# First edge pass: one slot-word copy for each message, behind that message's own scatter

**Trace summary.** The page is one execution under the profiler, slowest core; times in us unless marked ns, Lnnn a source line. Parts: engine busy times, 40 slices in busy tenths (PEclk is TensorE's granted clock), DMA queues, the critical chain, the costliest instruction groups (busy, mean ns, idle before and its releaser), DMA issues.

```text
span 1760.8 us, 34245 instructions
## 1 busy us (share of the span) xinstructions
PE 1421.0 (81%) x9211; PEld 1290.5 (73%) x9211; DVE 1162.9 (66%) x2506; ACT 992.2 (56%) x1866; POOL 627.6 (36%) x577
## 2 busy tenths in 40 slices
PE   5233079995388888888888859999589999999998
PEld 3233069994388888888888848888467799999998
DVE  5866977876776767767667766666555555555555
ACT  1323056673377777777777724444436566666665
POOL 0470812224377777777777730000200100111100
PEclk9655579997699999999999979999769999999999
DMA  7850284363466666666666669885100000000002
GB/s 224 304 177 0 64 302 159 123 213 100 150 201 198 201 189 199 203 187 200 199 193 200 194 246 341 298 299 199 56 0 1 19 1 19 19 18 18 1 0 73
DMA packets 115744, 254.64 MB, mean 145 GB/s; under 512 B 26655, under 2 KB 63132, under 8 KB 109262
## 3 DMA queue, kind: packets, MB, share of 16 engines
q1 hardware_dynamic: 88960, 189.72, 33.9%
q0 software_dynamic: 26704, 63.96, 10.0%
HBM read 157.08 MB, written 98.21 MB: 145 GB/s over the span
## 4 chain that ended last, share of the span: by engine, by line
PE 63%; DVE 19%; issue 7%; ACT 5%; DMA 3%; POOL 1%; DVEq 1%; SPq 0%; ACTq 0%; POOLq 0%
PE psum L569 42%; PE psum L1185 6%; DVE msgs L1999 6%; PE psum L1114 2%; DVE xws L1984 2%; ACT eh L1491 2%; DVE stats L1624 2%; DVE xn L1635 2%; PE psum L1169 1%; DVE runs L1760 1%; PE psum L1168 1%; PE psum L1189 1%; PE psum L1188 1%; PE psum L970 1%; PE psum L981 1%
## 5 line engine op out<-in xcount | busy, mean ns | idle before, releaser
L933 POOL DMA_INDIRECT msg_d<-msgs x416 | 424.4, 1020 | 159.3 <-DVE msgs L1999 94.0
L569 PE MATMUL psum<-wf2s,eh 128*128 128x256 f32 x2496 | 374.1, 286 | 82.8 <-DVE xws L1984 82.6
L569 PEld LDWEIGHTS psum<-wf2s,eh 128*128 128x128 f32 x2496 | 326.8, 191 | 104.0 <-DVE msgs L1999 95.0
L2130 DVE TENSOR_TENSOR h<-h_full,h 128x500 fp32r<-128x500 f32 (+1 forms) x224 | 152.6, 685 | 181.2 <-ACT h L1603 181.2
L1498 ACT ACTIVATE ends_x<-psum 128x256 f32<-128x256 f32 x416 | 161.8, 389 | 142.6 <-PE psum L1169 138.2
L1603 ACT ACTIVATE h_full<-psum,shf,scl 128x500 f32<-128x500 f32 (+1 forms) x224 | 163.0, 728 | 126.0 <-PE psum L569 124.6
L949 POOL CAST dw<-dw_full 128x1536 fp32r<-128x1536 f32 x8 | 13.0, 1629 | 591.8 <-PE psum L569 364.2
L1999 DVE TENSOR_TENSOR msgs<-psum,ends_x 128x256 f32<-128x256 f32 x416 | 174.3, 419 | 63.4 <-ACT ends_x L1498 62.8
L1989 DVE TENSOR_TENSOR eh<-eh_full,eh 128x512 fp32r<-128x512 f32 x208 | 144.1, 693 | 79.7 <-ACT eh L1491 75.0
L1603 ACT ACTIVATE h<-psum,shf,scl 128x500 fp32r<-128x500 f32 (+1 forms) x224 | 162.4, 725 | 0.0
L569 PEld LDWEIGHTS psum<-dw,h 128*125 128x125 f32 x1200 | 149.6, 186 | 12.7 <-DVE x_sb L2151 7.4
(11 more groups left out here) (249 smaller groups left out, 2546.6 us busy)
## 6 DMA issues: line engine op xcount, KB each, us to landing
half_in<-msg_d SPq DMA_DIRECT2D x50, 1161.0 KB
drow<-in_dst SPq DMA_DIRECT2D x104, 256.0 KB
w_full<-in_w SPq DMA_DIRECT2D x16, 1024.0 KB, 5.8
xw<-xn_d SPq DMA_DIRECT2D x208, 64.0 KB
msg_d<-zeros SPq DMA_DIRECT2D x25, 387.0 KB, 11.5
att3s<-att_high_d SPq DMA_DIRECT2D x208, 40.0 KB
msg_d<-msgs POOLq DMA_INDIRECT x416
rbf_full<-in_rbf_t SPq DMA_DIRECT2D x5, 832.0 KB, 13.2
```

The costliest lines, as they stand in the source:

```text
L569: ins = pe.matmul(dst, l[i], r[j], start=first and at == 0, stop=last and at == n - 1)
L933: pool.indirect_dma_start(msg_d, bass.IndirectOffsetOnAxis(ap=msgs[b][:, t, D + 1:MSG_ROW].bitcast(I32), axis=0), msgs[b][:, t, :], None, ...
L2130: dve.tensor_tensor(dst[1][:, o, 0:m], h_full[layer][o][:, 0:m], dst[0][:, o, 0:m].bitcast(F32), ALU.subtract).then_inc(low, 1)
```

**Starting point.**

| what | value |
|---|---|
| median of 3 runs | 1763.14 us (1761.89 to 1764.01) |
| profiled execution | 1762.54 us, span 1760.8 us |
| busy over the span | PE 1421.0 us (81%), DVE 1162.9 (66%), ACT 992.2 (56%), POOL 627.6 (36%) |
| messages (L1999, DVE), x416 | 174.3 us busy, 419 ns each, from 471.0 to 1019.0 us |
| slot copies (L1995, DVE), x104 | 158 / 160 / 406 ns (min, median, max) |
| scatters (L933, POOL), x416 | 424.4 us busy, 1020 ns each, mostly started 1.28 us apart |
| first messages of four chunks | start at 607.59, 612.76, 618.03 and 623.20 us |

**Computes.**

```python
row, col = (edge_index[0], edge_index[1])
filt = jax.nn.silu(rbf @ Wf1 + bf1) @ Wf2 + bf2
msg = x[col] * filt
agg = jax.ops.segment_sum(msg, row, num_segments=x.shape[0])
```

**Change tried.** The copy of the slot words, one operation for the four messages of a chunk after waits for four scatters, becomes four operations, one for each message, each after a wait for the one scatter that last used that part of the buffer. The first stands where the old copy stood, the others each directly behind the message before.

```diff
-            def message_slots(c, b, n):
+            def message_slots(c, b, n, t):
                 if warm(c, 2):
-                    for t in range(WT):
-                        dve.wait_ge(put[b][t], (n - 1) * 16)
-                dve.tensor_copy(msgs[b][:, :, D:MSG_ROW].bitcast(I32), msg_slot[:, bass.ds(c * WT, WT), :])
+                    dve.wait_ge(put[b][t], (n - 1) * 16)
+                dve.tensor_copy(msgs[b][:, t, D:MSG_ROW].bitcast(I32), msg_slot[:, bass.ds(c * WT + t, 1), :].rearrange("p o e -> p (o e)"))
...
-                message_slots(c, b, n)
+                message_slots(c, b, n, 0)
                 window_message(c, b, 0)
+                message_slots(c, b, n, 1)
                 if left:
                     window_hidden_low(*nxt, 0)
                 window_message(c, b, 1)
+                message_slots(c, b, n, 2)
                 if left:
                     one_hot(*nxt, next_n(b, n))
                 window_message(c, b, 2)
+                message_slots(c, b, n, 3)
                 if left:
                     rows_low(*nxt)
                     window_hidden_low(*nxt, 1)
```

**Forecast.** The prediction took a loop through TensorE, ScalarE and VectorE to bound the stage. Two copies on it cost 32 us, less 7 for stalls and 4 for backlog: 21 us slower, 1,782 us, range 1,765 to 1,800.

**After the run.** New time over old: 1.0058, so slower.

The changed kernel takes 1773.76 us (median of 5 runs, 1772.25 to 1774.17) against 1763.14 us before, a ratio of 1.0058 with a 95% interval of 1.0043 to 1.0073. It is 10.6 us slower. The profiled execution took 1773.76 us, with a span of 1772.0 us.

The account below looks back on a forecast made before the run.

Parts of the forecast that it names:

- What bounds the stage: From about 468 to 1,031 us, a loop TensorE, ScalarE, VectorE, TensorE sets the chunk period; TensorE waits 82.6 us for low rows.
- Which copies are free: The second copy falls into 0.73 us of VectorE idle time before the hidden low; the third and fourth lie on the loop.
- The price of the two copies: Third and fourth copies, in the VectorE run on the loop, cost 22 to 41 us over 102 chunks, say 32.
- The lower bound: The operation behind a copy started 0.11 us later, so two copies cost at least 0.22 us a chunk.
- The upper bound: Each copy's own semaphore wait and register arithmetic was estimated to raise its price to as much as 0.2 us.
- The stalls given back: Old copy's joint wait for four scatters: mean period 5.285 us against about 5.22 undisturbed, so some 7 us come back.
- The backlog: A slower VectorE leaves GpSimd no backlog of scatters, bringing the last scatters some 4 us closer to the last message.
- The sum: Copies on the loop less stalls and backlog, 32 - 7 - 4 = 21 us slower; 1,782 us predicted.

**Why the direction was right and the size too large.**

**Main cause.** The changed kernel is 10.6 us slower because two of its three added copies lie in the run of VectorE work that TensorE waits for at the start of each chunk. With the copies taken off that run and all else kept, the chunk period fell from 5.387 to 5.216 us, and the kernel took 1758.6 us instead of 1773.8. So their place costs 0.171 us a chunk, 17.4 us over 102 chunks. TensorE's wait for the low rows, which end that run, fell with it from 95.9 to 78.9 us, by 17.0 us. Against it stand 7 us of stalls that the separate waits took away. 17.4 - 7.0 = 10.4 us. The direction was forecast with its reason; that the time came within 9 us of the forecast is partly luck, as two terms were wrong in opposite directions.

**What bounds the stage: right.** The prediction named the loop from TensorE through ScalarE and VectorE back to TensorE, whose first matmuls of a chunk wait for the low rows, the last of the VectorE run. That wait grew from 82.6 to 95.9 us.

**Which copies are free: right.** Two were said to lie in idle time and two on the loop. With only one of the two left on it, the period was 5.284 us: 0.068 us for the copy ahead of the one-hot, and 0.103 us for the one ahead of the low rows.

**The price of the two copies: too large.** This is the term that was mis-sized. The prediction set 0.22 us a chunk as the least and took 32 us in all, adding to each copy the cost of its own semaphore wait and register arithmetic. Measured were 0.171 us and 17.4 us. The lower bound rested on one pair of rows in which a message started 0.11 us behind a copy. But the one-hot starts only 0.07 us behind its copy. VectorE in the changed kernel, 800 to 812 us:

```profile
804.79 0.16 DVE L1994 COPY msgs<-msg_slot 128x2 int32 x1
804.86 0.48 DVE L1979 TENSOR_SCALAR hot<-drow,wstart 128x512 fp32r<-128x512 int32 x1
```

The low rows start 0.16 us behind their copy, but they came 0.45 us behind message 2 even without a copy between, and now come 0.51 us behind it (medians), so the copy delays them by 0.06 us. The upper bound, 0.2 us a copy with its wait and register arithmetic, had no row behind it. The waits cost nothing that can be seen: with both taken out of the run and put ahead of the first copy, the undisturbed periods stayed at 5.43 and 5.35 us. The register arithmetic wasn't taken out by itself; it lies within the measured 0.07 and 0.06 us.

The price of the second copy, 0.103 us, isn't all its own. Instructions that write `xws` on VectorE, kernel before, 480 to 1010 us (duration ns min/median/max):

```profile
L1984 DVE TENSOR_TENSOR xws<-xw,xws x101: 421/423/423, 480.0 to 1008.9; 64x256 fp32r<-64x256 f32 x101
```

The same of the changed kernel:

```profile
L1984 DVE TENSOR_TENSOR xws<-xw,xws x98: 423/466/483, 482.4 to 1005.3; 64x256 fp32r<-64x256 f32 x98
```

The low rows take 0.04 us longer. GpSimd in the changed kernel, 800 to 812 us:

```profile
804.28 1.18 POOL L933 DMA_INDIRECT msg_d<-msgs  x1 [0.31 <-issue]
805.76 0.97 POOL L933 DMA_INDIRECT msg_d<-msgs  x1 [0.30 <-DVE msgs L1998]
```

A scatter starts at 805.76, the low rows at 805.75. In the trace after, 100 of 102 low rows start within 0.03 us of a scatter's start, and these are the long ones. The two others took 0.42 us, and one of them (at 627.99 us) fell into a pause of GpSimd. With the copies off the run, no low rows start within 0.03 us of a scatter's start, and all take 0.42 us. So some 0.06 us of the second copy's price is the copy, and 0.04 us goes with a meeting with GpSimd. That the meeting is the cause is read from these times; no run moved the scatters alone.

The Trainium skill says in "SBUF — State Buffer", section "Who interferes with whom", that a VectorE instruction with two SBUF inputs contends with a GpSimd instruction that reads SBUF. The low rows have two such inputs, and the trace agrees in kind, with 466 against 423 ns, though the stretch is small beside the 0.97 us of the scatter.

**The stalls given back: right.** Predicted were 7 us from the difference of mean and undisturbed period. With the copies off the loop and separate waits the period was 0.069 us below that of before, 7.0 us over 102 chunks. Put back alone, the joint wait raised the period from 5.387 to 5.443 us, and the kernel took 1776.6 us. The mechanism shows in the trace of before: GpSimd pauses, its scatters start up to 4 us behind the end of their messages, and the joint wait then holds VectorE until the last of four has landed. A wait for each message's own scatter comes late enough to find it done.

**The backlog: wrong.** The prediction took off 4 us, saying that beside a slower VectorE GpSimd keeps no backlog and ends closer to the last message; no row was given for the 4 us. This step failed: the opposite happened. GpSimd in the changed kernel, 622 to 640 us:

```profile
626.72 0.98 POOL L933 DMA_INDIRECT msg_d<-msgs  x1 [0.30 <-issue]
630.54 0.98 POOL L933 DMA_INDIRECT msg_d<-msgs  x1 [2.85 <-issue]
```

After this pause of 2.85 us the scatters start 3.4 to 4.0 us behind the end of their messages, almost to the end of the stage (632 to 1005 us). They don't catch up, although three of four are 1.28 us apart, because about one in a chunk takes 1.1 to 1.3 us. On average a scatter starts 3.1 us after its message ends, where it was 1.8 us before the change and 1.6 us with the joint wait put back; with separate waits and the copies off the run, a faster VectorE, it was 3.3 us. So the stalls were what let GpSimd catch up, not a slower VectorE. At the end nothing was gained: the last scatter starts 10.9 us after the last message starts, as before. Most of that is one scatter of 6.63 us (7.56 before) beneath an addition that VectorE starts behind the last message, and three more scatters follow it in both kernels.

**The sum.** The prediction had 32 - 7 - 4 = 21 us, which gives 1,784 us; its last line says 1,782, and no step tells of the difference. The runs showed 17.4 - 7.0 - 0 = 10.4 us. The two errors, 14.6 us too much and 4 us too much taken off, partly cancel, and 1,782 us stands against 1,774 measured.

**What to carry to other kernels.**

Splitting a wait into finer ones can pay even when the operation behind it is tiny. But each added operation needs a place of its own, found in the timeline: the same four copies and waits made this kernel 10.6 us slower with two of them in the run that another engine waits for, and 4.7 us faster with all of them in idle time or behind that run. Price an added operation by how much later the one behind it starts, counted from the one ahead of it, and not by its duration or by another pair of rows. And count GpSimd's phase in: with the two copies on the run cut into two of one word each, the added operations cost 0.09 us a chunk, and the one-hot behind them, which now started late in a scatter, took 0.25 us more.

**What the runs showed of the hardware that was not expected.**

**A long VectorE addition holds up a scatter.** After the last message VectorE adds two tiles in SBUF. VectorE in the changed kernel, 1031.5 to 1033 us:

```profile
1031.98 6.82 DVE L2032 TENSOR_TENSOR x_sb<-x_sb,xn 125x6400 f32<-125x6400 f32 x1
```

GpSimd in the same kernel, 1000 to 1050 us:

```profile
1033.02 6.63 POOL L933 DMA_INDIRECT msg_d<-msgs  x1 [0.30 <-issue]
1039.95 0.97 POOL L933 DMA_INDIRECT msg_d<-msgs  x1 [0.30 <-issue]
1041.22 0.97 POOL L933 DMA_INDIRECT msg_d<-msgs  x1 [0.30 <-issue]
1042.50 0.98 POOL L933 DMA_INDIRECT msg_d<-msgs  x1 [0.30 <-issue]
```

The scatter takes 6.63 us instead of 0.98 and ends 0.85 us after the addition (1038.80); in the kernel before it was 7.56 us, ending 0.84 us after the addition. The Trainium skill says in "SBUF — State Buffer", section "Who interferes with whom", that a probe showed `tensor_copy` stalling a DMA but not `tensor_tensor`, and infers as the reason that `tensor_tensor` takes only the read interface of the port pair shared with GpSimd, while descriptor generation needs the write interface. Here, in all six kernels traced, the scatter that started while the addition ran took 6.6 us or more and ended 0.84 or 0.85 us after it, and the measurement decides. A scatter that had started before the addition was not held (1031.74 us in the changed kernel, 0.97 us). Which part of the scatter is held stays open, and a variant with the addition elsewhere wasn't tried.

**Pauses of GpSimd.** Pauses of 2.4 to 2.9 us between two scatters fell three times in the kernel before (until 623.7, 764.4 and 905.9 us) and once in the changed one. In all six kernels traced the first comes behind the 113th scatter of this pass. In the two with a joint wait, a second and a third follow, each 106 scatters later; in the four with separate waits, where the scatters stay some 4 us behind, none does. No run was made to find what causes or ends them, and that stays open.

**Scatters in step with VectorE.** In the changed kernel a scatter starts with the low rows in 100 of 102 chunks, ahead of the pause, when the scatters are 0.9 to 1.7 us behind the end of their messages, as well as after it. Why they lock to that phase stays open.
